# Fused two-layer decoder: causal mask added by VectorE, row sums over pre-added keys

## The edit

In step S of layer 1 the mask matmuls are gone. VectorE now issues four fused operations (one for each half of each bank, 256 columns) that add a float32 mask from SBUF to the scores, write the sum back to PSUM and take the maximum of each row. GpSimd adds the two key blocks of prob into a new tile key_sum (which lies in the buffer of the routed expert rows) after each second T of a head group. The matmuls of ones leave step P and form a step of their own, U, that reads key_sum; so there are half as many. The load of the routed expert rows, which shares that buffer, is issued after the last U, not after step Y. The order of the steps in stage p3 and the two first numbers of AHEAD3 are new. The new semaphores keys_added and heads_summed order GpSimd against TensorE.

```diff
@@ -81,8 +81,9 @@
     for g in range(ROUNDS_T[a]):
         out += [("T", a, s, g, k) for k in range(2 if a is L1 else 1)]
         if g:
-            out.append(("P", a, s, g - 1))
-    return out + [("P", a, s, ROUNDS_T[a] - 1)]
+            out += [("P", a, s, g - 1)] + ([("U", a, s, g - 1)] if a is L1 else [])
+    last = ROUNDS_T[a] - 1
+    return out + [("P", a, s, last)] + ([("U", a, s, last)] if a is L1 else [])
 
 
 def tail_steps(a, s, meanwhile=()):
@@ -126,10 +127,10 @@
 
 TURNS1 = ("A B D A C G B A2 B A C B G D B C B A2 D2 C D2 B A C D G C B D C2 B D G A B C D B E D B A D E D C D A "
           "G B F B F E G F A2 E B A2 E F A F2 G F B A2 B A F B A B A C B3 C G A C2 F")
-TURNS3 = ("B3 A3 B D2 A D A D A B D F A D A F B A B A B D A C D3 B C F A C B D A F A B3 C D A E A E B E C B3 D "
-          "A2 B2 A2 C B2 D C A C A C B C B2 C B A B A B A B E A B A D A C B2 A2 B A B A2 B2 A2 B A B A B C A B "
-          "A B2 A2 B A3 C B C A B4 A B3 A B A B2 A B A B2 A B A4 B A3")
-AHEAD1, AHEAD3 = (22, 17, 6, 0, 0, 0, 0), (16, 23, 15, 15, 4, 4)
+TURNS3 = ("B4 A3 D A D B3 A D A2 B D2 A F A F2 A D A3 D C D C D B D A B D C A F A C B D B2 D A C A C E B E B C "
+          "B D B D B A C A B A2 B C B A2 C E B3 A B2 A B C A B E A B A C A C B2 A5 B A B A B4 A2 B A B A B A B "
+          "A B A2 C2 B A2 B4 A B A B3 A B A B3 A B2 A B A2 B2 A B A4 B A2")
+AHEAD1, AHEAD3 = (22, 17, 6, 0, 0, 0, 0), (18, 27, 15, 15, 4, 4)
 
 
 def interleaved(streams, turns, aheads):
@@ -162,12 +163,11 @@
         return ["Q"]
     if kind == "T":
         return ["Q"] if a.big else ["Q", "Q"]
+    if kind == "P" and a is L1:
+        return ["O"]
+    if kind == "U" or kind == "P" and a is L1X:
+        return ["D"] if step[3] == 0 else []
     if kind == "P":
-        sums = ["D"] if a.big and step[3] == 0 else []
-        if a is L1:
-            return sums + ["O"]
-        if a is L1X:
-            return sums
         return ["O"] if step[3] == 0 else []
     if kind == "B":
         return ["Q"]
@@ -182,6 +182,8 @@
     narrow = not isinstance(a, Attn) or not a.big
     if kind in ("C", "CK", "D", "L", "RN", "RL", "Z", "Y"):
         return ()
+    if kind == "S" and a is L1:
+        return ((64, 128),)
     if kind in ("S", "T") and a in (L0, L1):
         return ((32, 128), (32, 32)) if narrow else ((64, 128), (64, 64))
     if kind in ("S", "T") and a is L1X:
@@ -189,7 +191,9 @@
     if kind == "T" or kind == "S" and a is L1F:
         return ((32, 128),)
     if kind == "P":
-        return {L1: ((128, 64), (128, 32)), L0X: ((128, 64),)}.get(a, ((128, 32),))
+        return ((128, 64),) if a in (L1, L0X) else ((128, 32),)
+    if kind == "U":
+        return ((128, 32),)
     if kind == "N" and narrow:
         return ((128, 32),)
     if kind == "R3":
@@ -283,7 +287,7 @@
         gate_w = w_early[:, 512:576]
         gate_b = w_early[:, 576:640]
         sel_m = w_early[:, 0:256].bitcast(BF16).rearrange("p (g k) -> p g k", g=4)
-        masks = w_early[:, 256:640].bitcast(BF16).rearrange("p (u c) -> p u c", u=2)
+        score_mask = w_early[:, 256:640]
         b0_o = sb("b0_o", [128, 128])
         bx_o = sb("bx_o", [128, 128])
 
@@ -315,6 +319,7 @@
         xt_in = [u[:, 256:512] for u in union]
         xs = [u[:, 512:512 + 2 * XW].rearrange("p (t d) -> p t d", t=2) for u in union]
         routed = [u[:, :].rearrange("p (t k d) -> p t k d", t=2, k=TOPK) for u in union]
+        key_sum = [u[:, 0:1024].rearrange("p (u q) -> p u q", u=2) for u in union]
         x3_in = pair("x3_in", [128, 2, D])
         tri = x3_in[0][:, :, :].rearrange("p t d -> p (t d)")
         x_tok = pair("x_tok", [128, 2, D])
@@ -695,21 +702,11 @@
                 if turned:
                     carry_wait(pe)
                 if a is L1:
-                    for part in (1, 0) if turned else (0, 1):
-                        if part == 0:
-
-                            for n, q0 in enumerate((128, 0)):
-                                for u in range(2):
-                                    r = rows64(u)
-                                    last = mm(banks[:, u, 256 * n:256 * n + 256], qb[s][r, which, q0:q0 + 128],
-                                              kb[s][r, which, :], start=(n == 0 and not turned), stop=(n == 1 and turned),
-                                              skip_group_check=True)
-                        else:
-                            for u in range(2):
-                                for w in range(2):
-                                    r, o = rows64(w ^ u), rows64(w)
-                                    last = mm(banks[o, u, 128:512], ident_add[r, r], masks[r, u, :],
-                                              start=turned, stop=not turned, skip_group_check=True)
+                    for n, q0 in enumerate((128, 0)):
+                        for u in range(2):
+                            r = rows64(u)
+                            last = mm(banks[:, u, 256 * n:256 * n + 256], qb[s][r, which, q0:q0 + 128], kb[s][r, which, :],
+                                      start=True, stop=True)
                 elif a is L1X:
                     for t in range(2):
                         last = mm(banks[:, t, :], xb[s][:, 128 * t:128 * t + 128], a_xb[s][:, 512 * which:512 * which + 512],
@@ -866,40 +863,22 @@
                 else:
                     for i in range(1 if a.big else 2):
                         pe.wait_ge(*v.drained(("T", a, s, g, 0), i))
-                values, turned = ("V", a, s, 3 if a is L1 else 0), step in turned_steps[v.tag]
+                values = ("V", a, s, 3 if a is L1 else 0)
                 if g == 0 and a is not L1X:
                     pe.wait_ge(*v.drained(values))
                 if a is L1:
                     slot = 4 * (g % 2)
-                    o_fill, d_fill = (step, 1 if g == 0 else 0), (("P", a, s, 0), 0)
-                    for summing in (True, False) if turned else (False, True):
-                        if summing:
-                            if g == 0:
-                                pe.wait_ge(*v.may_fill(*d_fill))
-                            sums = v.bank(*d_fill)
-                            for k in range(2):
-                                for u in range(2):
-                                    for t in range(2):
-                                        for j in range(2):
-                                            r, c = 64 * t + 32 * j, 256 * j + 128 * t
-                                            last = mm(sums[r:r + 32, 0:128], ones_g[:, u, g, :],
-                                                      prob[s][:, slot + 2 * k + u, c:c + 128],
-                                                      start=(g == 0 and k == 0 and u == 0),
-                                                      stop=(g == 3 and k == 1 and u == 1))
-                            if g == 3:
-                                last.then_inc(v.full(*d_fill), 1)
-                        else:
-                            pe.wait_ge(*v.may_fill(*o_fill))
-                            bank = v.bank(*o_fill)
-                            for j in range(2):
-                                for k in range(2):
-                                    for u in range(2):
-                                        h = 4 * g + 2 * j + u
-                                        last = mm(bank[64 * u:64 * u + 64, j * 256:(j + 1) * 256],
-                                                  v_big[s][:, k, h * 64:(h + 1) * 64],
-                                                  prob[s][:, slot + 2 * k + u, j * 256:(j + 1) * 256],
-                                                  start=(k == 0), stop=(k == 1))
-                            last.then_inc(v.full(*o_fill), 1)
+                    pe.wait_ge(*v.may_fill(step))
+                    bank = v.bank(step)
+                    for j in range(2):
+                        for k in range(2):
+                            for u in range(2):
+                                h = 4 * g + 2 * j + u
+                                last = mm(bank[64 * u:64 * u + 64, j * 256:(j + 1) * 256],
+                                          v_big[s][:, k, h * 64:(h + 1) * 64],
+                                          prob[s][:, slot + 2 * k + u, j * 256:(j + 1) * 256],
+                                          start=(k == 0), stop=(k == 1))
+                    last.then_inc(v.full(step), 1)
                 elif a is L1X:
                     d_fill = ("P", a, s, 0), 0
                     if g == 0:
@@ -940,6 +919,22 @@
                                           start=(g == 0 and k == 0), stop=(k == 1), skip_group_check=True)
                     if g == ROUNDS_T[a] - 1:
                         last.then_inc(v.full(*fill), 1)
+            elif kind == "U":
+                g, fill = step[3], (("U", a, s, 0), 0)
+                pe.wait_ge(y.keys_added[s], v.at(4, g + 1))
+                if g == 0:
+                    pe.wait_ge(*v.may_fill(*fill))
```

(49 more changed lines are left out.)

## The program it belongs to

```python
qkv = (x @ W_qkv + b_qkv).reshape(B, S, 3 * 16, 64)
Q, K, V = qkv[:, :, :16, :], qkv[:, :, 16:32, :], qkv[:, :, 32:, :]
scores = jnp.einsum('bqhi,bkhi->bhqk', Q, K) / jnp.sqrt(64.0)
scores = scores + jnp.triu(jnp.full((S, S), -10000.0), k=1)
probs = jax.nn.softmax(scores, axis=-1)
vals = jnp.einsum('bkhi,bhqk->bqhi', V, probs).reshape(B, S, 1024)
return vals @ W_out + b_out
```

## Where the time went without the edit

| | before |
|---|---|
| time, median of 3 runs | 1836.53 us (1833.07 to 1843.28) |
| the profiled execution: its own time / its span | 1843.71 us / 1841.9 us |
| busy over the span: TensorE matmuls (PE) | 1621.6 us (88%) |
| TensorE weight loads (PEld, overlap PE) | 1056.1 us (57%) |
| VectorE (DVE) | 1112.8 us (60%) |
| ScalarE (ACT) | 824.2 us (45%) |
| GpSimd (POOL) | 234.6 us (13%) |
| chain that ended last, by engine | PE 56%, DVE 24%, ACT 7%, issue 6%, POOL 4% |
| mean granted TensorE clock | 0.958 of full speed |

### Its profile

One profiled execution on the slowest core, in us unless ns is written; L12 is line 12 of the kernel. 1 busy time (PEld: TensorE's weight loads), 2 busy tenths in 40 slices (PEclk: granted clock), 3 DMA queues, 4 the chain that ended last, 5 costly groups with the idle time before them and its releaser, 6 DMA issues.

```text
span 1841.9 us, 41698 instructions
## 1 busy us (share of the span) xinstructions
PE 1621.6 (88%) x17616; PEld 1056.1 (57%) x17616; DVE 1112.8 (60%) x2248; ACT 824.2 (45%) x1515; POOL 234.6 (13%) x392
## 2 busy tenths in 40 slices
PE   3888988999878969998998998998998998998986
PEld 1555555555537735665665664674675665665653
DVE  6187777787653454574575475485386387276363
ACT  1555655556522224444344345345445445435422
POOL 0011110111006610110010011011011011011011
PEclk9999999999968989999999999999999999999997
DMA  8421111211138440010010010011011011000000
GB/s 259 166 101 51 65 53 47 69 51 48 46 110 123 104 148 1 32 50 13 18 64 13 19 53 24 19 41 35 19 41 36 5 55 35 2 24 27 4 1 6
DMA packets 64809, 95.70 MB, mean 52 GB/s; under 512 B 9239, under 2 KB 47105, under 8 KB 63891
## 3 DMA queue, kind: packets, MB, share of 16 engines
q1 hardware_dynamic: 61491, 89.20, 14.4%
q0 software_dynamic: 2560, 3.46, 2.0%
q10 hardware_dynamic: 576, 0.39, 0.1%
HBM read 56.02 MB, written 38.80 MB: 51 GB/s over the span
## 4 chain that ended last, share of the span: by engine, by line
PE 56%; DVE 24%; ACT 7%; issue 6%; POOL 4%; DMA 1%; DVEq 0%; ACTq 0%; SPq 0%; POOLq 0%; PEldq 0%
PE psum L990 7%; DVE peak L1281 5%; PE psum L804 5%; PE psum L898 5%; ACT prob L1158 3%; PE psum L647 3%; PE psum L662 3%; PE psum L885 3%; PE psum L672 3%; DVE w_shared L1281 3%; PE psum L856 2%; PE psum L813 2%; POOL rstd L1456 2%; PE psum L799 2%; PE psum L966 2%
## 5 line engine op out<-in xcount | busy, mean ns | idle before, releaser
L1158 ACT ACTIVATE prob<-psum 128x1024 f32<-128x1024 f32 (+1 forms) x352 | 322.7, 945 | 352.3 <-PE psum L793 107.5
L1281 DVE TENSOR_REDUCE w_shared<-psum 128x4 bf16<-128x1024 f32 (+1 forms) x160 | 194.1, 1223 | 188.2 <-PE psum L711 123.8
L1281 DVE TENSOR_REDUCE peak<-psum 128x4 bf16<-128x1024 f32 (+1 forms) x160 | 190.7, 1217 | 17.7 <-PE psum L736 11.8
L1453 POOL TENSOR_TENSOR rstd<-moments,eps 128x2 f32<-128x2 f32 x64 | 15.4, 241 | 1015.0 <-DVE moments L1203 1015.0
L804 PE MATMUL psum<-qt,kt 64*128 64x256 f32 x1024 | 131.4, 376 | 0.0
L898 PE MATMUL psum<-prob,v_big 128*64 128x256 f32 x1024 | 124.6, 385 | 0.2 <-issue 0.2
L804 PEld LDWEIGHTS psum<-qt,kt 64*128 64x128 f32 x1024 | 98.5, 189 | 10.9
L898 PEld LDWEIGHTS psum<-prob,v_big 128*64 128x64 f32 x1024 | 68.0, 136 | 43.0 <-issue 11.9
L1309 DVE TENSOR_TENSOR qt<-qt,psum 128x1024 f32<-128x1024 f32 x32 | 38.4, 1218 | 85.3 <-PE psum L966 85.3
L939 PE MATMUL psum<-prob,va 128*32 128x256 f32 (+1 forms) x1536 | 87.7, 354 | 0.4 <-ACT prob L1158 0.2
L1102 ACT ACTIVATE kt<-psum,b_qk 128x256 f32<-128x256 f32 x128 | 53.7, 470 | 52.6 <-PE psum L662 52.3
(11 more groups left out here) (327 smaller groups left out, 3242.6 us busy)
## 6 DMA issues: line engine op xcount, KB each, us to landing
zd<-kx SPq DMA_DIRECT2D x24, 512.0 KB, 5.8
union<-zd SPq DMA_DIRECT2D x16, 768.0 KB, 4.3
w_late<-ad SPq DMA_DIRECT2D x16, 512.0 KB, 3.6
w_late<-vd SPq DMA_DIRECT2D x16, 512.0 KB, 4.5
ad<-union SPq DMA_DIRECT2D x16, 256.0 KB, 2.2
vd<-union SPq DMA_DIRECT2D x16, 256.0 KB, 2.3
xg<-union SPq DMA_DIRECT2D x16, 192.0 KB, 2.0
w_late<-in_w1T SPq DMA_DIRECT2D x1, 2816.0 KB, 10.4
```

Of the source, the lines that this page charges most:

```text
L1158: nc.scalar.activation(prob_of[a][s][:, slot + 2 * i:slot + 2 * i + 2, 0:n], v.pair(step, i)[:, :, 0:n], ACT.Exp, scale=a.scale).then_inc( ...
L1281: nc.vector.tensor_reduce(dst, src, axis=AX.X, op=ALU.max).then_inc(v.free(step), 1)
```

## Timing with the edit

New time over old: 1.0050, so close to no change.

The changed kernel takes 1846.55 us (median of 18 runs, 1844.24 to 1855.01), the kernel before, on the same chips, 1838.0 us (18 runs). The ratio is 1.0050, with a 95% interval of 1.0037 to 1.0062. The profiled executions have spans of 1846.6 us and 1841.9 us; the one of the kernel before was a long one (1843.7 us by its own time, 5.7 above its median, against 1.9 for the changed kernel), so what is read from the two profiles explains 4.7 us of difference and not 8.5.

A forecast was written before the change was run, and what follows sets the result against it. Stage p3 was taken as bound by TensorE, matmuls busy 130.5 of 140 us a pair. 80 us of removed work less 25 us of waits gives 55 us, from 1836.5 to about 1780 us, range 1752 to 1822 us.

The forecast's parts named there:

- 80 us of work taken off TensorE: Stage p3: removing the mask matmuls (46 us) and halving the matmuls of ones (34 us) relieves TensorE by 80 us.
- a quarter to a third of the 80 us as given back to such waits: Stage p3: TensorE's waits for later-freed score banks and for rstd queued behind GpSimd take back 25 us, leaving 55.
- The work that was forecast for the helpers: VectorE's four pieces, 0.42 us each, add 0.46 us a step, about 93 us a pair; GpSimd's additions add 23.
- It runs in the slack between T and U: GpSimd's key-block addition, at most 2.9 us, eight times a pair, fits between steps T and U of p3.
- The rival that was named for GpSimd: A layer norm's rstd, for which VectorE already waits, can queue behind GpSimd's addition; no separate size or chance given.
- 46 had been forecast: Mask matmuls in layer 1's step S: 0.36 us for each of 128 steps, 46 us off TensorE.
- 34 had been forecast: Halving the matmuls of ones gives TensorE back 0.53 us for each of 64 head groups, 34 us.
- The named way to end slower: Fused operation at half rate, 0.8 us a piece: VectorE 119 us a pair, kernel about 1855 us; slower overall 0.07.

## Review

### Why the prediction was wrong: TensorE's relief was smaller, and two helpers cost more than it

The forecast was 1780 us, 3% faster, from 80 us of work taken off TensorE less 25 us for waits. The kernel became 8.5 us slower. In order of weight:

**The main cause: what VectorE and GpSimd took over costs about 40 us.** With VectorE's maxima put back to one plain maximum over unmasked scores and GpSimd's additions left out (so that the row sums lack half of the keys), but with TensorE's work as after the change, the kernel takes 1806.1 us against 1846.5 with both: 40 us by the medians, 43 us (2.3%) by the ratios to the kernel before, 0.9817 and 1.0050. The fused maxima alone, put back, give 28 us (ratio 0.9897), the additions alone, left out, 24 us (0.9918). The two overlap. In the trace it is TensorE's waits for VectorE that grew, from 6.8 us to 10.5 in a pair of sequences (a stretch of 142 to 144 us), and of these the waits for the row maxima of layer 1's self-attention and cross-attention from 1.3 to 5.1.

The sum by the medians: 80 us were forecast to leave TensorE. 22 of them weren't there, 26 were lost even without the helpers' price, and the helpers' price took 40, which leaves the kernel 8 us slower.

**The waits were mis-sized.** The step that failed is "a quarter to a third of the 80 us as given back to such waits". All of it was given back, 66 us of waits and lower clock where 25 had been put, against 58 us of work that really left. The work that was forecast for the helpers came out right in sum: VectorE has 93.1 us a pair (forecast 93), and an addition on GpSimd takes 2.35 us (forecast at most 2.9). For VectorE that is partly luck: the fused pieces added 6 us a pair and not 7.4, and operations held up by GpSimd's additions, which the forecast didn't have, added 2. What failed was to compare averages: 93 us of work in a pair of 130 looked like slack. VectorE's maxima come in bursts, and there TensorE stands still. In one such burst VectorE was busy for 4.8 of 5 us in both kernels, and TensorE for 2.6 us, against 4.1 before; it waited up to 2.3 us for the maxima of one step. Moving the mask alone, with all else as before, made the kernel 0.8% slower (1.0076), although TensorE lost 4.2 us of work a pair: idle time rose by 3.4 us and the loss to the clock by 1.7.

**The clock was left out.** Over a pair the loss to the lower clock level (0.50, that is 1.2 GHz) went from 2.9 us to 6.0; the clock now falls behind two bursts of a pair in which TensorE idles, where it mostly fell behind one. That is an estimated 25 us over eight pairs if each is as the six measured ones. It is no trait of the one profiled execution: the mean granted clock of the whole kernel was 0.938 to 0.953 in twenty executions of the changed kernel, 0.951 to 0.968 in 24 of the kernel before. With TensorE's work as after the change, either price alone brings the loss to 3.4 us only, and without either it is 2.9 us as before. But idling alone does not decide it. With the mask alone moved the loss was 4.6 us with an idle time of 13.2 us a pair; with the halved products and no additions it was 3.4 us with 14.4 us idle. And in that run the clock stayed at 1.00 through the second burst, though TensorE was busy there for only 2.8 of 5 us.

**"It runs in the slack between T and U" was right for TensorE and wrong for VectorE.** T are the exponentials, U the products of ones, and the addition on GpSimd stands between them. TensorE doesn't wait at the products of ones (0.0 us). But GpSimd's addition of two SBUF tiles holds up VectorE: an addition of two SBUF tiles there that takes 0.42 us took 2.00 us each of the seven times that it met one. The maxima behind it came late: TensorE waited 10.4 us for them in a stretch of 833 us, against 0.9 us with the additions left out. With the halved products kept and only the additions left out (the second block of keys is then missing from the row sums) the kernel takes 1821.8 us. By the profiles the additions make a pair 4.2 us longer, 1.4 of it idle time and 2.6 the clock. With the additions left out and all products back it takes 1847.9 us, as much as the changed kernel (1846.5). So this half of the change, on top of the other, is a trade at par: 3.2 us of TensorE a pair for as much in waits and clock. The rival that was named for GpSimd, a layer norm's rstd queueing behind the addition, isn't what the rows show: the wait of x_norm for rstd was 17.8 us before and 13.3 us after.

**The 80 us were too many.** They came from the busy times of two groups, 43.0 us for the mask and 60.2 us for the products of ones. Busy times of neighbouring matmuls overlap: the mask's four took 0.36 us by the group's busy time but 0.29 us from their start to the next matmul's. And halving the products of ones doesn't halve their time: 1.06 us before, 0.64 us after, by the same measure. By the account of six even pairs, the mask took 4.2 us a pair with it, 34 us in all where 46 had been forecast, and the products of ones 3.2 us, 25 in all where 34 had been forecast. Compared directly, the two kernels differ by 7.3 us of work a pair, about 58 us in all. (Each is the measured pair times eight.)

**Even without the helpers' price only about 32 us of the 58 were gained.** With both prices taken away TensorE still idles 12.7 us a pair, 2.9 us more than before: its waits for ScalarE went from 2.7 to 4.6 us, those for VectorE from 6.8 to 7.7. For VectorE, that TensorE reaches its waits sooner when it has less to do is the likely reason; it wasn't isolated. For ScalarE the new order of the steps is a rival: every run in it has 4.5 or 4.6 us of such waits, the two runs with a changed kernel in the old order 3.1 and 3.2. No run takes both prices away in the old order, so this part stays open.

**The new order did not cause it.** The whole change in the old order takes 1856.4 us (1.0098), the new order 1846.5 us. The named way to end slower, a fused operation at half the rate of the plain addition, did not happen either: a piece starts every 0.38 us, against 0.42 forecast. That this rival's 1855 us lies near the measured time is luck: it had 119 us of VectorE work in a pair, and 93 were measured.

### What to carry to other kernels

On a TensorE that is busy for 93% of a stage, as here, work moved off it pays only if the engine that takes it has slack in the bursts where TensorE already waits for it; look at 5 us windows around those waits, not at shares of the span, and test one half of such a change at a time: here the mask's half alone was a loss (1.0076), and the other half, added to it, a draw. Size what is removed from start to start of neighbouring matmuls, since groups' busy times overlap. Before giving GpSimd a long operation on SBUF tiles, list VectorE's operations with two SBUF inputs that can meet it and follow who waits behind them.

### What the runs showed of the hardware that was not expected

- A fused add-and-maximum of 128x256 with its result row written back to PSUM costs VectorE 0.38 us from start to start, though the profile gives it 457 ns and another 142 ns for the read of the accumulator.
- A GpSimd addition of 2.35 us hardly touched those fused operations (one PSUM, one SBUF input): the 58 that met one took 463 ns on average, the others 457. It stretched an addition of two SBUF tiles from 0.42 to 2.00 us, in seven of seven meetings, and casts from SBUF to SBUF (rpart) from 0.23 to 0.73 us in eight of eight.
- The clock loss does not follow from the waits at one place. With and without GpSimd's additions TensorE waited the same 14.0 us in the same window (757 to 1590 us) for the fused maxima at L708, yet the loss to the clock was 6.0 us a pair with them and 3.4 us without. What decides whether the clock falls behind a burst isn't shown.
